# A float32 recommender layer on one core: step 0's loads dealt over two queues, step 1 pass by pass, bank adds placed one by one

## The chip, the cores and the metric

The kernel runs on one core of a Trainium2 chip. The metric is the device time of one execution in microseconds; the time before is the median of three runs.

## The reference

With x of 1024 x 2048, emb of 2048 x 512 and three weight matrices, all float32:

```
sum_emb     = x @ emb
sum_sq      = (x * x) @ (emb * emb)
interaction = 0.5 * (sum_emb * sum_emb - sum_sq)
h           = relu(interaction @ mlp1_w.T + mlp1_b)
out         = x @ linear_w.T + linear_b + h @ mlp2_w.T + mlp2_b
```

## The kernel before, in words

**Precision.** TensorE multiplies a 32-bit type of less precision than float32 (float32r). Each operand is therefore split into a leading part, a cast to that type (`sta_hi` for weights, `mov_hi` for x), and a rest, the difference to the original (`sta_lo`, `mov_lo`). A product is three matmuls: hi x hi, hi x lo, lo x hi. A "cast" below makes a leading part, a "rest" the difference. In most of the kernel ScalarE casts (`leading`, L367) and VectorE subtracts (`rest`, L500).

**Stages.** First x @ [emb | linear_w.T] is done in Strassen's manner: seven block products PA to PG of four steps each, 28 steps in all. Each step covers two tiles of 128 of the inner dimension and has 24 matmuls of 128x128 by 128x512 (4 banks x 2 tiles x 3 passes). Then 16 steps of squares (24 matmuls each) give sum_sq, and two small layers of a perceptron follow (L338). A product needs its two operand blocks or their sum or difference, which VectorE makes (`combine_w`, `combine_x`, L464 to L498): steps 8 to 11 (PC) need differences of two w blocks, which makes those loads twice as large, 1 MB.

**Rings.** The operands of step n stand in slot n % 3 of a ring. SyncE loads the raw weights of step n once the weights' rest of step n - 3 has been made (L203), and it issues all loads of x in between, in one program order: x of its own step first, then w, then a tile of the blocks A21 and A22 that are wanted from step 8 on (L217 to L228). ScalarE casts step n's operands once TensorE has ended step n - 3 (L372).

**Banks.** Four of the eight PSUM banks take a product's sum and the other four those of another (`BANK_SET`): PA 0, PB 1, PC 1, PE 0, PD 1, PF 0, PG 0. PA, PC, PE and PG are read out by ScalarE (`evict`, L384), PB, PD and PF are added onto results by VectorE (`evict`, L510 to L521, four adds of 128x512 at L520). PC uses the same banks as PB right behind it, so that step 8 waits bank by bank for PB's adds (L295), and step 24 in the same way for PF's. In VectorE's program the four adds of a product stand together, behind the rests of the second step after the product's end (L552): for PB that is behind the combinations for step 10 and the rests of step 9.

**The start.** Step 0 is taken apart so that TensorE can begin early. SyncE loads its two x tiles (L216, 256 KB each, rows of 2 KB) and goes on with step 1's x (L198) and weights (L210). ScalarE issues four loads of 128 KB with rows of 1 KB: emb tile 0, linT tile 0, emb tile 1, linT tile 1 (L421 to L424), then casts the weight pieces as they land (L426, L428, L430). VectorE casts x tile t (L527), makes the weights' rest (L529) and x's rest (L532), tile 0 before tile 1. TensorE runs tile 0 in three passes of four matmuls, hi x hi, w rest x hi, hi x x rest, and then tile 1 in the same way. Step 1 is an ordinary step: TensorE waits for both casts and both rests (L286 to L289) before its first matmul, since each bank takes all three kinds of matmul in turn.

The program's lines that the change touches: the loads at L215 and L421 to L424, TensorE's loop at L284, ScalarE's `leading` at L367, VectorE's `rest` at L500, `evict` at L510 and its loop at L535.

Of the kernel before, what the change touches and what calls it, by code (L numbers as in the profile page):

```python
# [5 lines left out]
F32 = mybir.dt.float32  # L6
# [12 lines left out]
STEPS = 4  # L19
# [14 lines left out]
def build(nc, xT, emb, linT, w1T, w2T, bias, outT):  # L34
# [12 lines left out]
    with ExitStack() as ctx:  # L47
# [41 lines left out]
        x0_lo_ready = sem("x0_lo_ready")  # L89
        w0_lo_ready = sem("w0_lo_ready")  # L90
# [103 lines left out]
        def _(sp):  # L194
# [20 lines left out]
            for t in range(2):  # L215
                sp.dma_start(x[:, A11 * 8 + t, :], xT[t, :, 0:NB]).then_inc(x0_loaded[t], 16)  # L216
# [39 lines left out]
        def _(pe):  # L256
# [27 lines left out]
            for n in range(1, SL_STEPS):  # L284
# [81 lines left out]
        def _(eng):  # L366
            def leading(n):  # L367
# [9 lines left out]
                nc.scalar.copy(sta_hi[:, slot(n):slot(n) + 2, :], w_source(n)).then_inc(w_hi_ready, 1)  # L377
                if i in (PC, PE_, PD, PF):
                    eng.wait_ge(x_combined, x_combinings(n))
                else:  # L380
                    eng.wait_ge(x_loaded[{PA: A11, PB: A12, PG: A22}[i]][j], 16)
                nc.scalar.copy(mov_hi[:, slot(n):slot(n) + 2, :], x_source(n)).then_inc(x_hi_ready, 1)  # L382
# [39 lines left out]
            eng.dma_start(w_raw[:, 0, NH:], linT[0, :, 0:NH]).then_inc(l0_loaded, 16)  # L422
            eng.dma_start(w_raw[:, 1, 0:NH], emb[1, :, 0:NH]).then_inc(w0_loaded, 16)
# [39 lines left out]
        def _(dve):  # L463
# [36 lines left out]
            def rest(n, w_src, x_src, w_tiles=2):  # L500
                dve.wait_ge(w_hi_ready, n)
                hi = sta_hi[:, slot(n):slot(n) + w_tiles, :].bitcast(F32)
                nc.vector.tensor_tensor(sta_lo[:, slot(n):slot(n) + w_tiles, :], w_src, hi, ALU.subtract  # L503
                                        ).then_inc(w_lo_ready, 1)
                dve.wait_ge(x_hi_ready, n)
                nc.vector.tensor_tensor(mov_lo[:, slot(n):slot(n) + 2, :], x_src,  # L506
                                        mov_hi[:, slot(n):slot(n) + 2, :].bitcast(F32), ALU.subtract
                                        ).then_inc(x_lo_ready, 1)

            def evict(i):  # L510
                for d in range(DT):
                    if d < DT - 1:
                        dve.wait_ge(bank_summed, i * (DT - 1) + d + 1)
                    else:
                        dve.wait_ge(step_done, (i + 1) * STEPS)
                    j = C_AT[i] + d % 2

                    dve.wait_ge(act_evicted, acts({PB: PA, PD: PE_, PF: PC}[i]))  # L518
                    to = (s if d < 2 else lin)[:, j, :]
                    nc.vector.tensor_tensor(to, to, psum[:, BANK_SET[i] * DT + d, :], ALU.add  # L520
                                            ).then_inc(dve_evicted, 1)  # L521
# [13 lines left out]
            for n in range(1, SL_STEPS + KT):  # L535
                if n + 1 < SL_STEPS:
                    combine_w(n + 1)
                    combine_x(n + 1)
                if n < SL_STEPS:
                    rest(n, w_source(n), x_source(n))  # L540
                else:
                    k = n - SL_STEPS
                    dve.wait_ge(e_sq_ready, k + 1)
                    dve.wait_ge(x_sq_ready, k + 1)
                    dve.wait_ge(w_hi_ready, n)
                    nc.vector.tensor_tensor(sta_lo[:, slot(n), :], eq_sq(k), sta_hi[:, slot(n), :].bitcast(F32),  # L546
                                            ALU.subtract).then_inc(w_lo_ready, 1)
                    dve.wait_ge(x_hi_ready, n)
                    nc.vector.tensor_tensor(mov_lo[:, slot(n):slot(n) + 2, :], xq_sq(k),  # L549
# [3 lines left out]
                if j == STEPS - 1 and i in (PB, PD, PF):  # L553
                    evict(i)
# [66 lines left out]
```

## Time and profile before

| | us |
|---|---|
| median of 3 runs | 298.39 (297.9 to 300.49) |
| profiled execution | 298.69 |
| its span in the profile | 296.9 |
| TensorE busy | 288.0 (97%) |
| VectorE busy | 166.0 (56%) |
| ScalarE busy | 136.5 (46%) |

The span is the time from the first to the last instruction in the profile; the execution's own time has 1.8 us around it. A busy matmul time of about 390 ns includes a pipelined tail that overlaps the next one: the pitch from start to start is what a matmul costs. Line numbers are those of the kernel. L258 is the helper through which all matmuls of the steps and the squares go, L341 that of the perceptron. In the rows PE is TensorE, PEld its weight load, DVE VectorE, ACT ScalarE, and SPq and ACTq are SyncE's and ScalarE's issues of transfers. The granted clock of TensorE was 1.0 throughout.

### The profile page before, as it was taken

Reading aid. Unit: us, or ns where it says so; the run is one execution under the profiler, and the core shown is the slowest. Engines: PE = TensorE matmul, PEld = TensorE weight load, DVE = VectorE, ACT = ScalarE, POOL = GpSimd, SP = SyncE. Lnnn points to the kernel's source line nnn. Section 1 sums busy time; section 2 is a strip of 40 time slices with the busy share of each in tenths; the row PEclk is TensorE's granted clock in tenths of the full one; section 3 lists DMA queues with packets and bytes.
Section 4 is the critical chain, followed back from the end, with each engine's and each line's share of the span. In section 5 each row is a group of like instructions: output and inputs, shape, how many; then the busy total and the mean of one; then the engine's idle time right before and its main releaser. Section 6 shows DMA issues by size and latency. Waiting matters only on the chain.

```text
span 296.9 us, 3222 instructions
## 1 busy us (share of the span) xinstructions
PE 288.0 (97%) x1267; PEld 235.6 (79%) x1267; DVE 166.0 (56%) x172; ACT 136.5 (46%) x167; POOL 0.2 (0%) x4
## 2 busy tenths in 40 slices
PE   6799999799999999999999999999999999999996
PEld 2588888588888888888888888888888888888885
DVE  2656369999757689977643242545332439322332
ACT  2536542445454442542565854947646414544000
POOL 0000000000000000000000000000000000000000
PEclk9999999999999999999999999999999999999999
DMA  6999988342322675229466354353420000000222
GB/s 214 373 373 372 365 295 245 100 140 72 121 94 81 200 210 182 79 99 301 196 250 245 108 180 137 120 181 125 138 76 1 0 0 2 1 0 0 79 100 106
DMA packets 31103, 44.26 MB, mean 149 GB/s; under 512 B 2288, under 2 KB 20976, under 8 KB 31088
## 3 DMA queue, kind: packets, MB, share of 16 engines
q1 hardware_dynamic: 30512, 43.53, 43.5%
q10 hardware_dynamic: 576, 0.52, 0.6%
q8 instruction: 10, 0.16, 0.2%
q14 instruction: 5, 0.04, 0.0%
HBM read 41.95 MB, written 2.10 MB: 148 GB/s over the span
## 4 chain that ended last, share of the span: by engine, by line
PE 81%; DMA 10%; DVE 3%; SPq 3%; issue 1%; ACT 1%; DVEq 0%; ACTq 0%
PE psum L258 66%; PE psum L341 15%; DMA w_raw<-linT 10%; SPq L210 2%; DVE sta_lo L503 2%; DVE sig L469 1%; ACT sta_hi L377 1%; DVE mov_lo L506 0%; SPq L198 0%; SPq L216 0%; DVE s L520 0%; DVE lin L587 0%; SPq L225 0%; DVE tau L498 0%; DVEq L518 0%
## 5 line engine op out<-in xcount | busy, mean ns | idle before, releaser
L258 PE MATMUL psum<-mov_hi,sta_hi 128*128 128x512 f32 x352 | 136.8, 391 | 4.8 <-DVE s L520 1.9
L258 PE MATMUL psum<-mov_hi,sta_lo 128*128 128x512 f32 x352 | 136.1, 389 | 0.0
L258 PE MATMUL psum<-mov_lo,sta_hi 128*128 128x512 f32 x352 | 136.0, 389 | 0.0
L258 PEld LDWEIGHTS psum<-mov_hi,sta_hi 128*128 128x128 f32 x352 | 66.0, 188 | 20.7 <-issue 2.5
L258 PEld LDWEIGHTS psum<-mov_hi,sta_lo 128*128 128x128 f32 x352 | 66.0, 188 | 14.2 <-DVE sta_lo L529 0.4
L258 PEld LDWEIGHTS psum<-mov_lo,sta_hi 128*128 128x128 f32 x352 | 66.1, 188 | 13.7
L546 DVE TENSOR_TENSOR sta_lo<-sig,sta_hi 128x512 fp32r<-128x512 f32 x16 | 11.1, 693 | 54.0 <-ACT sta_hi L419 54.0
L377 ACT CAST sta_hi<-w_raw 128x1024 fp32r<-128x1024 f32 x19 | 20.0, 1053 | 46.0 <-PE psum L258 38.1
L503 DVE TENSOR_TENSOR sta_lo<-w_raw,sta_hi 128x1024 fp32r<-128x1024 f32 x19 | 23.3, 1224 | 23.0 <-ACT sta_hi L377 23.0
L414 ACT ACTIVATE mov_hi<-x 128x1024 fp32r<-128x1024 f32 x16 | 17.0, 1060 | 30.8 <-PE psum L258 30.8
L506 DVE TENSOR_TENSOR mov_lo<-x,mov_hi 128x1024 fp32r<-128x1024 f32 x19 | 23.1, 1217 | 0.0
L382 ACT CAST mov_hi<-x 128x1024 fp32r<-128x1024 f32 x19 | 19.9, 1049 | 0.0
L377 ACT CAST sta_hi<-tau 128x1024 fp32r<-128x1024 f32 x8 | 8.4, 1053 | 24.2 <-PE psum L258 24.2
L549 DVE TENSOR_TENSOR mov_lo<-x,mov_hi 128x1024 fp32r<-128x1024 f32 x16 | 19.5, 1220 | 0.0
L412 ACT ACTIVATE x<-x 128x1024 f32<-128x1024 f32 x16 | 16.7, 1046 | 0.0
L587 DVE SCALAR_TENSOR_TENSOR lin<-psum,b_sb,lin 128x512 f32<-128x512 f32 (+1 forms) x9 | 6.2, 692 | 14.1 <-PE psum L341 14.1
L581 DVE TENSOR_TENSOR h_lo<-s,h_hi 128x512 fp32r<-128x512 f32 x8 | 5.5, 693 | 15.2 <-ACT h_hi L459 15.2
L341 PE MATMUL psum<-h_lo,w_hi 128*128 128x512 f32 (+1 forms) x36 | 13.2, 365 | 0.0
L341 PE MATMUL psum<-h_hi,w_lo 128*128 128x512 f32 (+1 forms) x36 | 13.2, 365 | 0.0
L341 PE MATMUL psum<-h_hi,w_hi 128*128 128x512 f32 (+1 forms) x36 | 13.2, 365 | 0.0
L341 PE MATMUL psum<-u_hi,w_hi 128*128 128x512 f32 x32 | 12.4, 389 | 0.0
L341 PE MATMUL psum<-u_lo,w_hi 128*128 128x512 f32 x32 | 12.4, 389 | 0.0
(49 smaller groups left out, 203.9 us busy)
## 6 DMA issues: line engine op xcount, KB each, us to landing
x<-xT SPq DMA_DIRECT2D x31, 512.0 KB, 7.0
w_raw<-emb SPq DMA_DIRECT2D x35, 256.0 KB, 2.9
w_raw<-linT SPq DMA_DIRECT2D x35, 256.0 KB, 4.4
sig<-emb SPq DMA_DIRECT2D x16, 256.0 KB, 3.4
outT<-lin SPq DMA_DIRECT2D x7, 256.0 KB, 2.0
w_raw<-w1T SPq DMA_DIRECT2D x1, 1024.0 KB, 5.3
w_raw<-w2T SPq DMA_DIRECT2D x1, 1024.0 KB, 7.5
x<-xT SPq DMA_DIRECT2D x2, 256.0 KB, 3.9
```

The lines of the kernel that those rows point to most:

```text
L210: sp.dma_start(w_part(n, op)[:, :, c0:c0 + NH], src[k:k + 2, :, nh * NH:(nh + 1) * NH].rearrange("a p n -> p a n")).then_inc(w_loaded[n % ...
L258: return nc.tensor.matmul(psum[:, bank, :], sta[:, st, d * P:(d + 1) * P], mov[:, mt, :], start=start, stop=stop, skip_group_check=skip)
L341: mm = nc.tensor.matmul(psum[:, bank, c0:c1], w[:, d, o * P:(o + 1) * P], m[:, at_ + d, c0:c1], start=d == 0 and p == 0, stop=d == DT - 1 ...
L377: nc.scalar.copy(sta_hi[:, slot(n):slot(n) + 2, :], w_source(n)).then_inc(w_hi_ready, 1)
L382: nc.scalar.copy(mov_hi[:, slot(n):slot(n) + 2, :], x_source(n)).then_inc(x_hi_ready, 1)
L412: nc.scalar.activation(xq_sq(k), xq_raw(k), ACT.Square).then_inc(x_sq_ready, 1)
L414: nc.scalar.activation(mov_hi[:, slot(n):slot(n) + 2, :], xq_raw(k), ACT.Square).then_inc(x_hi_ready, 1)
L503: nc.vector.tensor_tensor(sta_lo[:, slot(n):slot(n) + w_tiles, :], w_src, hi, ALU.subtract).then_inc(w_lo_ready, 1)
L506: nc.vector.tensor_tensor(mov_lo[:, slot(n):slot(n) + 2, :], x_src, mov_hi[:, slot(n):slot(n) + 2, :].bitcast(F32), ALU.subtract).then_inc ...
L546: nc.vector.tensor_tensor(sta_lo[:, slot(n), :], eq_sq(k), sta_hi[:, slot(n), :].bitcast(F32), ALU.subtract).then_inc(w_lo_ready, 1)
L549: nc.vector.tensor_tensor(mov_lo[:, slot(n):slot(n) + 2, :], xq_sq(k), mov_hi[:, slot(n):slot(n) + 2, :].bitcast(F32), ALU.subtract).then_ ...
L587: nc.vector.scalar_tensor_tensor(out=lin[:, j, c0:c1], in0=psum[:, bank, c0:c1], scalar=b_sb[:, 2, o:o + 1], in1=lin[:, j, c0:c1], op0=ALU ...
```

## The change

Four edits. (1) Step 0's loads: SyncE issues x tile 0, linT tile 0 and emb tile 1; ScalarE issues emb tile 0, x tile 1 and linT tile 1. (2) Step 1 runs in three passes of eight matmuls (hi x hi, w rest x hi, hi x x rest), each behind its own wait; the cast of its x moves from ScalarE to VectorE, with a semaphore of its own, `x1_hi_ready`, and ScalarE counts its next x cast double. (3) VectorE's adds of PB, PD and PF are split up: in the iteration in which they stood, add 0 goes behind the combination of w, add 1 behind that of x, add 2 behind the weights' rest and add 3 behind x's rest. (4) VectorE's loop is split at step 28; the operations of the squares are as before.

```diff
--- before.py
+++ after.py
@@ -212,8 +213,9 @@
                                      ).then_inc(w_loaded[n % RING], 16)
 
 
-            for t in range(2):
-                sp.dma_start(x[:, A11 * 8 + t, :], xT[t, :, 0:NB]).then_inc(x0_loaded[t], 16)
+            sp.dma_start(x[:, A11 * 8, :], xT[0, :, 0:NB]).then_inc(x0_loaded[0], 16)
+            sp.dma_start(w_raw[:, 0, NH:], linT[0, :, 0:NH]).then_inc(l0_loaded, 16)
+            sp.dma_start(w_raw[:, 1, 0:NH], emb[1, :, 0:NH]).then_inc(w0_loaded, 16)
             for n in range(1, SL_STEPS):
                 i, j = divmod(n, STEPS)
                 if i == PA:
@@ -281,7 +283,23 @@
                     mm = product(d, sta_hi, t, d, mov_lo, t)
             mm.then_inc(step_done, 1)
 
-            for n in range(1, SL_STEPS):
+
+            pe.wait_ge(w_hi_ready, 1)
+            pe.wait_ge(x1_hi_ready, 1)
+            for d in range(DT):
+                for t in range(2):
+                    product(d, sta_hi, slot(1) + t, d, mov_hi, slot(1) + t)
+            pe.wait_ge(w_lo_ready, 1)
+            for d in range(DT):
+                for t in range(2):
+                    product(d, sta_lo, slot(1) + t, d, mov_hi, slot(1) + t)
+            pe.wait_ge(x_lo_ready, 1)
+            for d in range(DT):
+                for t in range(2):
+                    mm = product(d, sta_hi, slot(1) + t, d, mov_lo, slot(1) + t)
+            mm.then_inc(step_done, 1)
+
+            for n in range(2, SL_STEPS):
                 i, j = divmod(n, STEPS)
                 pe.wait_ge(w_hi_ready, n)
                 pe.wait_ge(x_hi_ready, n)
@@ -375,11 +393,14 @@
                 else:
                     eng.wait_ge(w_loaded[n % RING], w_landed(n))
                 nc.scalar.copy(sta_hi[:, slot(n):slot(n) + 2, :], w_source(n)).then_inc(w_hi_ready, 1)
+                if n == 1:
+
+                    return
                 if i in (PC, PE_, PD, PF):
                     eng.wait_ge(x_combined, x_combinings(n))
                 else:
                     eng.wait_ge(x_loaded[{PA: A11, PB: A12, PG: A22}[i]][j], 16)
-                nc.scalar.copy(mov_hi[:, slot(n):slot(n) + 2, :], x_source(n)).then_inc(x_hi_ready, 1)
+                nc.scalar.copy(mov_hi[:, slot(n):slot(n) + 2, :], x_source(n)).then_inc(x_hi_ready, 2 if n == 2 else 1)
 
             def evict(i):
                 if i == PA:
@@ -419,8 +440,7 @@
                 nc.scalar.activation(sta_hi[:, slot(n), :], eq_raw(k), ACT.Square).then_inc(w_hi_ready, 1)
 
             eng.dma_start(w_raw[:, 0, 0:NH], emb[0, :, 0:NH]).then_inc(e0_loaded, 16)
-            eng.dma_start(w_raw[:, 0, NH:], linT[0, :, 0:NH]).then_inc(l0_loaded, 16)
-            eng.dma_start(w_raw[:, 1, 0:NH], emb[1, :, 0:NH]).then_inc(w0_loaded, 16)
+            eng.dma_start(x[:, A11 * 8 + 1, :], xT[1, :, 0:NB]).then_inc(x0_loaded[1], 16)
             eng.dma_start(w_raw[:, 1, NH:], linT[1, :, 0:NH]).then_inc(w0_loaded, 16)
             eng.wait_ge(e0_loaded, 16)
             nc.scalar.copy(sta_hi[:, 0, 0:NH], w_raw[:, 0, 0:NH]).then_inc(w0_hi_ready, 1)
@@ -497,28 +517,32 @@
                     out, a, b = w_part(n, 0), w_part(n, 0), tau_part(j)
                 nc.vector.tensor_tensor(out, a, b, ALU.subtract).then_inc(w_combined, 1)
 
-            def rest(n, w_src, x_src, w_tiles=2):
+            def rest_w(n, source):
                 dve.wait_ge(w_hi_ready, n)
-                hi = sta_hi[:, slot(n):slot(n) + w_tiles, :].bitcast(F32)
-                nc.vector.tensor_tensor(sta_lo[:, slot(n):slot(n) + w_tiles, :], w_src, hi, ALU.subtract
+                hi = sta_hi[:, slot(n):slot(n) + 2, :].bitcast(F32)
+                nc.vector.tensor_tensor(sta_lo[:, slot(n):slot(n) + 2, :], source, hi, ALU.subtract
                                         ).then_inc(w_lo_ready, 1)
-                dve.wait_ge(x_hi_ready, n)
-                nc.vector.tensor_tensor(mov_lo[:, slot(n):slot(n) + 2, :], x_src,
-                                        mov_hi[:, slot(n):slot(n) + 2, :].bitcast(F32), ALU.subtract
+
+            def rest_x(n, source):
+                if n == 1:
+                    dve.wait_ge(x1_hi_ready, 1)
+                else:
+                    dve.wait_ge(x_hi_ready, n)
+                hi = mov_hi[:, slot(n):slot(n) + 2, :].bitcast(F32)
+                nc.vector.tensor_tensor(mov_lo[:, slot(n):slot(n) + 2, :], source, hi, ALU.subtract
                                         ).then_inc(x_lo_ready, 1)
 
-            def evict(i):
-                for d in range(DT):
-                    if d < DT - 1:
-                        dve.wait_ge(bank_summed, i * (DT - 1) + d + 1)
-                    else:
-                        dve.wait_ge(step_done, (i + 1) * STEPS)
-                    j = C_AT[i] + d % 2
-
-                    dve.wait_ge(act_evicted, acts({PB: PA, PD: PE_, PF: PC}[i]))
-                    to = (s if d < 2 else lin)[:, j, :]
-                    nc.vector.tensor_tensor(to, to, psum[:, BANK_SET[i] * DT + d, :], ALU.add
-                                            ).then_inc(dve_evicted, 1)
+            def evict(i, d):
+                if d < DT - 1:
+                    dve.wait_ge(bank_summed, i * (DT - 1) + d + 1)
+                else:
+                    dve.wait_ge(step_done, (i + 1) * STEPS)
+                j = C_AT[i] + d % 2
+
+                dve.wait_ge(act_evicted, acts({PB: PA, PD: PE_, PF: PC}[i]))
+                to = (s if d < 2 else lin)[:, j, :]
+                nc.vector.tensor_tensor(to, to, psum[:, BANK_SET[i] * DT + d, :], ALU.add
+                                        ).then_inc(dve_evicted, 1)
 
             nc.vector.memset(zeros[:], 0.0).then_inc(zeros_ready, 1)
 
@@ -532,26 +556,39 @@
                 nc.vector.tensor_tensor(mov_lo[:, t, :], x[:, A11 * 8 + t, :], mov_hi[:, t, :].bitcast(F32),
                                         ALU.subtract).then_inc(x0_lo_ready, 1)
 
-            for n in range(1, SL_STEPS + KT):
+
+            dve.wait_ge(x_loaded[A11][1], 16)
+            nc.vector.tensor_copy(mov_hi[:, slot(1):slot(1) + 2, :], x_source(1)).then_inc(x1_hi_ready, 1)
+            rest_w(1, w_source(1))
+            rest_x(1, x_source(1))
+
+            for n in range(2, SL_STEPS):
+
+                i, j = divmod(n - 2, STEPS)
+                ended = j == STEPS - 1 and i in (PB, PD, PF)
                 if n + 1 < SL_STEPS:
                     combine_w(n + 1)
+                if ended:
+                    evict(i, 0)
+                if n + 1 < SL_STEPS:
                     combine_x(n + 1)
-                if n < SL_STEPS:
-                    rest(n, w_source(n), x_source(n))
-                else:
-                    k = n - SL_STEPS
-                    dve.wait_ge(e_sq_ready, k + 1)
-                    dve.wait_ge(x_sq_ready, k + 1)
-                    dve.wait_ge(w_hi_ready, n)
-                    nc.vector.tensor_tensor(sta_lo[:, slot(n), :], eq_sq(k), sta_hi[:, slot(n), :].bitcast(F32),
-                                            ALU.subtract).then_inc(w_lo_ready, 1)
-                    dve.wait_ge(x_hi_ready, n)
-                    nc.vector.tensor_tensor(mov_lo[:, slot(n):slot(n) + 2, :], xq_sq(k),
-                                            mov_hi[:, slot(n):slot(n) + 2, :].bitcast(F32), ALU.subtract
-                                            ).then_inc(x_lo_ready, 1)
-                i, j = divmod(n - 2, STEPS)
-                if j == STEPS - 1 and i in (PB, PD, PF):
-                    evict(i)
+                if ended:
+                    evict(i, 1)
+                rest_w(n, w_source(n))
+                if ended:
+                    evict(i, 2)
+                rest_x(n, x_source(n))
+                if ended:
+                    evict(i, 3)
+
+            for n in range(SL_STEPS, SL_STEPS + KT):
+                k = n - SL_STEPS
+                dve.wait_ge(e_sq_ready, k + 1)
+                dve.wait_ge(x_sq_ready, k + 1)
+                dve.wait_ge(w_hi_ready, n)
+                nc.vector.tensor_tensor(sta_lo[:, slot(n), :], eq_sq(k), sta_hi[:, slot(n), :].bitcast(F32),
+                                        ALU.subtract).then_inc(w_lo_ready, 1)
+                rest_x(n, xq_sq(k))
                 if n == SL_STEPS + 6:
                     dve.wait_ge(w1_hi_ready, 1)
                     nc.vector.tensor_tensor(w1_lo[:], w_raw[:, 0:DT, :], w1_hi[:].bitcast(F32), ALU.subtract
```

## Rows read from the trace of the kernel before

**Rows 1.** Page: the head, and TensorE's line of section 1.
```profile
span 296.9 us, 3222 instructions
...
PE 288.0 (97%) x1267; PEld 235.6 (79%) x1267; DVE 166.0 (56%) x172; ACT 136.5 (46%) x167; POOL 0.2 (0%) x4
```

**Rows 2.** Chain that ended last, its last large piece: start, us, what.
```profile
54.25 196.12 PE psum L258 x864
```

**Rows 3.** Timeline of TensorE: start, us, what [idle before <-releaser].
```profile
4.66 0.94 PE L258 MATMUL psum<-mov_hi,sta_hi 128*128 128x512 f32 x2 [0.31 <-ACT sta_hi L426]
...
7.22 0.97 PE L258 MATMUL psum<-mov_hi,sta_lo 128*128 128x512 f32 x3
...
12.18 1.07 PE L258 MATMUL psum<-mov_lo,sta_hi 128*128 128x512 f32 x4
14.06 0.47 PE L258 MATMUL psum<-mov_hi,sta_hi 128*128 128x512 f32 x1 [0.81 <-DVE mov_lo L506]
...
52.00 0.39 PE L258 MATMUL psum<-mov_hi,sta_lo 128*128 128x512 f32 x1
54.25 0.47 PE L258 MATMUL psum<-mov_hi,sta_hi 128*128 128x512 f32 x1 [1.86 <-DVE s L520]
```

**Rows 4.** Timeline of ScalarE (ACT), then of VectorE (DVE), 7 to 17 us.
```profile
9.52 0.62 ACT L430 CAST sta_hi<-w_raw 128x512 fp32r<-128x512 f32 x1 [3.08 <-DMA w_raw<-linT]
10.36 1.06 ACT L377 CAST sta_hi<-w_raw 128x1024 fp32r<-128x1024 f32 x1 [0.21 <-DMA w_raw<-linT]
...
7.68 0.42 DVE L527 CAST mov_hi<-x 128x512 fp32r<-128x512 f32 x1
...
12.59 1.22 DVE L506 TENSOR_TENSOR mov_lo<-x,mov_hi 128x1024 fp32r<-128x1024 f32 x1
...
15.53 1.22 DVE L506 TENSOR_TENSOR mov_lo<-x,mov_hi 128x1024 fp32r<-128x1024 f32 x1
```

**Rows 5.** Three lines' step 0 loads: the issues, and their time to landing.
```profile
L216 SPq DMA_DIRECT2D x<-xT x2: 382/400/417, 0.7 to 1.2; - x2
...
DMA to landing us min/median/max: 3.2/3.9/4.7
L422 ACTq DMA_DIRECT2D w_raw<-linT x1: 459/459/459, 1.2 to 1.2; - x1
...
DMA to landing us min/median/max: 4.9/4.9/4.9
L424 ACTq DMA_DIRECT2D w_raw<-linT x1: 474/474/474, 2.1 to 2.1; - x1
...
DMA to landing us min/median/max: 7.4/7.4/7.4
```

**Rows 6.** Windows of all engines; last stand granted clock, DMA share, GB/s.
```profile
8.00:12.00 4.00, 3.04 (x14) 2.22 (x13) 1.93 (x4) 2.26 (x3) 0.00 (x0) 1.00 1.09 367
36.00:40.00 4.00, 4.00 (x20) 3.30 (x19) 0.53 (x1) 2.00 (x2) 0.00 (x0) 1.00 1.08 361
```

**Rows 7.** Timeline of VectorE, 39 to 57 us.
```profile
39.47 1.23 DVE L498 TENSOR_TENSOR tau<-w_raw 128x1024 f32<-128x1024 f32 x1 [4.78 <-DMA w_raw<-linT]
...
48.87 1.23 DVE L498 TENSOR_TENSOR tau<-w_raw 128x1024 f32<-128x1024 f32 x1 [0.23 <-DMA w_raw<-linT]
...
53.42 1.28 DVE L520 TENSOR_TENSOR s<-s,psum 128x512 f32<-128x512 f32 x2
...
55.81 1.22 DVE L498 TENSOR_TENSOR tau<-w_raw 128x1024 f32<-128x1024 f32 x1
```

**Rows 8.** The chain again, 43 to 49 us: SyncE's issues for step 10.
```profile
43.00 0.37 SPq L210
...
44.43 4.42 DMA w_raw<-linT
```

**Rows 9.** VectorE at step 22's weight combination; then section 6 of the page.
```profile
112.85 1.23 DVE L498 TENSOR_TENSOR w_raw<-w_raw 128x1024 f32<-128x1024 f32 x1 [0.44 <-DMA w_raw<-linT]
...
w_raw<-linT SPq DMA_DIRECT2D x35, 256.0 KB, 4.4
```

More of the change, by code:

```diff
@@ L89, in build @@
         x0_lo_ready = sem("x0_lo_ready")
+        x1_hi_ready = sem("x1_hi_ready")
         w0_lo_ready = sem("w0_lo_ready")
```

## Prediction, before the changed kernel was run

> **What bounds the kernel now.** I read the page's head first, then the chain that ended last, then TensorE's own timeline, because with TensorE busy for 97% of the span the only thing to win is time in which it does not start a matmul [rows 1]. The chain's last large piece shows that from 54.25 us on TensorE is released by nothing but itself: 864 matmuls in 196.12 us, so one every 0.227 us [rows 2], and the perceptron's behind them follow in the same way. A step of 24 matmuls is therefore worth 24 x 0.227 = 5.45 us. In the timeline the reader is to see the only places before that where the pitch breaks [rows 3]. Step 0 starts at 4.66; its last four matmuls start at 12.18 and it could have handed over at 12.18 + 4 x 0.227 = 13.09. Step 1 starts at 14.06. Then 168 matmuls (steps 1 to 7) follow without a break to 52.00, TensorE could go on at 52.23, but starts step 8 at 54.25: 2.02 us for a bank that VectorE (L520) had not added yet. So before 54.25 TensorE loses 3.0 us inside step 0 (24 matmuls take 13.09 - 4.66 = 8.43 instead of 5.45), 0.97 between steps 0 and 1, and 2.02 ahead of step 8: 6 us, the most that could be won. After that the change can win nothing; it can only lose.
>
> The second thing to see is who sets VectorE's time near 50 us. The transfers run at 367 GB/s at 8 us and still at 361 up to 40 us [rows 6]; VectorE sits idle for 4.78 us until the last weights of step 8 land at 39.45, and from 39.47 on it works without a real pause (0.23 us) beyond the evictions [rows 7]. That is a chain of bytes, not of TensorE.
>
> **The change, part by part.**
>
> *Step 0's loads.* Before, the two x tiles and then step 1's x stood on SyncE's queue, the four weight pieces on ScalarE's. Landings, issue plus latency [rows 5]: x tile 0 at 0.73 + 3.2 = 3.9, x tile 1 at 1.18 + 4.7 = 5.9; second piece on ScalarE's queue (linT 0) at 1.16 + 4.9 = 6.1, fourth (linT 1) at 2.13 + 7.4 = 9.5, so the third about 7.8. Each queue thus delivers one small transfer per 1.7 to 2.0 us, whether it has rows of 1 KB or 2 KB. In the new order linT 0 is second on SyncE's queue (about 6.0, as before), x tile 1 second on ScalarE's (about 5.9, as before), emb 1 third on SyncE's and linT 1 third on ScalarE's: about 7.8 instead of 9.5, bounds 7.0 (its rivals now have 1 KB rows too) and 9.5. Nothing changes in tile 0: ScalarE casts linT 0 on its landing, VectorE's rests follow, and TensorE's second pass starts at 7.22 [rows 3, 4]. From there 20 matmuls are left; VectorE casts x tile 1 at 7.68 as before, ScalarE casts weight tile 1 at 7.8 to 8.4, the two rests take 2 x 0.65 more, so to about 9.8, while TensorE asks for the first pass of tile 1 at about 9.1, for the weights' rest at 10.0 and for x's rest at 10.9. All hidden: step 0 ends at 7.22 + 20 x 0.227 + 0.2 (slow first ones) = 11.9 instead of 13.09. If linT 1 lands at 9.5 after all, it ends at 13.1.
>
> *Step 1 by passes.* The first pass (8 matmuls) needs only the two casts. Step 1's weights are at the end of a queue whose bytes are the same, so they land at 10.3 as before; ScalarE's cast runs 10.36 to 11.42 [rows 4]. VectorE casts x itself: one 128x1024 at twice the 0.42 us of the 128x512 row, 0.85 us, between about 9.8 and 10.7, in its idle time. The weights' rest runs 11.44 to 12.67 and x's rest 12.59 to 13.81 as before; they are asked for at 11.9 + 1.8 = 13.7 and 15.5. So step 1 starts at 11.9 instead of 14.06: 2.15 us won here. ScalarE loses a cast of 1.05 us there and is early by nothing, since step 2's weights land at 13.3. Step 2 then wants its x rest at 11.9 + 5.45 = 17.35, and has it at 16.75 [rows 4]. SyncE's stream is not moved: its loads for step 4 and on wait for the same weight rests, and are far ahead of the bytes. The two extra issues ahead of step 1's x cost SyncE 0.9 us, the one taken away gives 0.45 back; under a stream that has 8 us of loads waiting in it I set that at nothing, with bounds of -0.9 and +0.9 us, the issues' own time won or lost in full.
>
> *Bank adds one by one.* Before, all four adds of pass PB stood behind eight 128x1024 operations from 44 us on; the first began at 53.42 and TensorE at 54.25, so 0.83 us after an add begins its bank is usable [rows 3, 7]. An operation takes VectorE's place for (53.42 - 48.87)/4 = 1.14 us, an add for (55.81 - 53.42)/4 = 0.60. New order from the row at 48.87: weight combination, add 0 at 50.01, x combination, add 1 at 51.75, weights' rest, add 2 at 53.49, x rest, add 3 at 55.23; the next operation at 55.83, as before. Banks usable at 50.84, 52.58, 54.32 and 56.06. All sums they wait for are older. TensorE, 2.15 us earlier, is free at 52.23 - 2.15 = 50.1. It takes bank 0 at 50.84, is done with six matmuls (1.36) at 52.2, bank 1 at 52.58 to 53.94, bank 2 at 54.32 to 55.68, bank 3 at 56.06 to 57.45. Step 9 starts at 57.45 instead of 54.25 + 5.45 + 0.07 = 59.77: **2.3 us won in all**, not 2.15 + 2.02.
>
> *Why the two don't add.* VectorE's start at 48.87 hangs on a landing at 44.43 + 4.42 = 48.85, of loads whose issues begin at 43.00, released by the weights' rest of step 7, the third operation behind 39.47 (39.47 + 3 x 1.14), and so behind the combination that waited to 39.47 for bytes [rows 7, 8]. TensorE's earlier start moves none of these. Bounds of the start's part: with no gain at the start the same sum gives banks asked for at 52.2, 53.6, 54.9 and 56.3 and an end at 57.7: 2.1 us. So the start is worth 0.2 us by the end of step 8, and the adds carry the rest. Every microsecond by which the stream of bytes slips costs one.
>
> *The other adds (PD, PF).* VectorE now parks at adds 0 to 2 until TensorE has summed the bank, with combinations and rests behind it, and SyncE's loads behind those. At PD it is ready for add 0 at about 112.85 + 1.14 - 2.3 = 111.7 [rows 9]; step 19 starts at 54.25 + 0.07 + 11 x 5.45 - 2.3 = 112.0, so bank 0 is summed at about 113.4: a stall of 1.7 us that was none. Behind it stand a combination, a rest and two more adds, and the x rest of step 21 is done at about 118.8, wanted at 122.9: 4 us of cover. The load that the weights' rest releases then has some 7 us to its use and takes 4.4 in the median [rows 9]. At PF only the rests of step 25 queue up behind adds 0 to 2 (x's done at about 140, wanted at 144.7). I cost this at nothing; uncovered, it would be 1.7 us.
>
> The profiled execution took 298.69 us, 1.8 beside its span of 296.9; the median of the runs is 298.39, 0.3 below. I take the gain off the median: 298.39 - 2.3 = **296.1 us**.
>
> **A rule weighed.** On the rows alone, linT 1 comes 1.7 us sooner because it is third and not fourth on its queue [rows 5]. The Trainium skill (DMA: Bandwidth & Descriptors, section "Issuing engines are not separate DMA queues") speaks against this: all run on the same 16 engines, so that dealing loads out saves only the issuing. By it the start would win the 0.95 us of the later bound, the sum would be the third rival's, and the first rival would shrink to 3.0 us. The same page's "Queues, rings and completion order" has each engine take turns between queues by packet; the equal pace of 1 KB and 2 KB rows agrees, and by that the sum is mine.
>
> **The rivals.**
> *Both gains add.* If VectorE's chain starts 1.9 us sooner too (the bytes of step 8 land sooner, or the wait at 48.87 goes), 2.15 + 2.02 = 4.2 us: 294.2. For it: only 0.23 us of wait at 48.87. Against: full queue to 40 us, VectorE without pause behind it.
> *The stream slips (the slower end).* Two more 128 KB loads stand ahead of step 1's x on SyncE's queue. If each takes a turn of 1.8 us, as ScalarE's did, and not its share of 0.35 us at 370 GB/s, all that follows lands 2 x 1.45 = 2.9 us later, VectorE's chain too, and the sum is 2.3 - 2.9 = -0.6: 299.0. It decides from a slip of 2.3 us on. Against: from 8 us, with both queues still in use, the total ran at its full 367 GB/s [rows 6].
> *The start doesn't do what it says.* A load lands late, the adds alone work: 2.1 us, 296.3; it can't be told from the forecast by time, only in the trace.
>
> **Chances.** A measurement tells about 1% (3 us) from no change. Forecast, with the third rival in it, 0.69 (own range 295.2 to 297.2, stream -0.9 to +0.9 us); both gains 0.17; slip 0.08; another loss or gain 0.06. Range over them: 294.3 to 297.9. Faster by over 1% (under 295.4): the second case and a tail of the first, 0.24. Slower by over 1% needs a slip of 5.3 us: 0.04. Within 1%: 0.72.
>
> **What would show it.** Right: ScalarE casts weight tile 1 near 7.8; step 1 starts near 11.9; VectorE's first combination still at 39.5 and the one before add 0 at 48.9; in step 8 TensorE pauses four times for L520-like adds, about 0.7 and three times 0.4 us; no pause after. Wrong: the combination at 39.5 has moved by over 0.5 us, step 2 or step 7 (x rest at 44.1, wanted at 44.6) waits, or TensorE pauses at a step 20 to 25.

## The result and the profile after

The changed kernel takes 296.29 us (median of 11 runs, 295.89 to 296.85). The kernel before took 299.7 us in 11 runs beside it, and the ratio is 0.9904 with a 95% interval of 0.9883 to 0.9925. The forecast was 296.1. The median of before is not the 298.39 of its first three runs: its executions fall into two groups, which the section on the experiments takes up.

The profiled execution took 296.16 us. The head of its page and TensorE's line (against [rows 1]):

```profile
span 294.4 us, 3222 instructions
...
PE 289.0 (98%) x1267; PEld 235.3 (80%) x1267; DVE 166.3 (56%) x173; ACT 135.7 (46%) x166; POOL 0.2 (0%) x4
```

The span is 2.5 us shorter. The timeline of TensorE shows where, at the places of [rows 3] (start, us, what, [idle before <-releaser]):

```profile
11.22 0.98 PE L260 MATMUL psum<-mov_hi,sta_hi 128*128 128x512 f32 x3
...
43.89 0.39 PE L260 MATMUL psum<-mov_hi,sta_lo 128*128 128x512 f32 x1
44.40 0.47 PE L260 MATMUL psum<-mov_hi,sta_hi 128*128 128x512 f32 x1
...
49.70 0.39 PE L260 MATMUL psum<-mov_hi,sta_lo 128*128 128x512 f32 x1
50.62 0.47 PE L260 MATMUL psum<-mov_hi,sta_hi 128*128 128x512 f32 x1 [0.53 <-DVE s L544]
...
51.84 0.39 PE L260 MATMUL psum<-mov_hi,sta_lo 128*128 128x512 f32 x1
52.26 0.50 PE L260 MATMUL psum<-mov_hi,sta_hi 128*128 128x512 f32 x1
...
55.28 0.39 PE L260 MATMUL psum<-mov_hi,sta_lo 128*128 128x512 f32 x1
55.73 0.50 PE L260 MATMUL psum<-mov_hi,sta_hi 128*128 128x512 f32 x1
```

Step 1 starts at 11.22, 2.8 us earlier than the 14.06 of this profile of before (other executions with the old start have it at 13.25 to 13.5, others with the new one, at a full clock, at 10.97 to 11.69). Step 7 then waits 0.3 us (44.40 instead of 44.12) for the rest of its x, and step 8 takes its four banks at 50.62, 52.26, 53.99 and 55.73, each behind a short pause: 0.7, 0.2, 0.2 and 0.2 us over the pitch of 0.227. With six matmuls from 55.73, step 9 starts at 57.2 instead of 59.8. All that was won at the start and at the adds has become 2.5 us there, and in all the steps and squares behind it no start-to-start distance is out of pitch.

The timeline of VectorE over the same stretch, against [rows 7]:

```profile
39.51 1.23 DVE L518 TENSOR_TENSOR tau<-w_raw 128x1024 f32<-128x1024 f32 x1 [5.08 <-DMA w_raw<-linT]
...
48.65 1.23 DVE L518 TENSOR_TENSOR tau<-w_raw 128x1024 f32<-128x1024 f32 x1
49.79 0.68 DVE L544 TENSOR_TENSOR s<-s,psum 128x512 f32<-128x512 f32 x1
50.39 1.22 DVE L489 TENSOR_TENSOR sig<-x 128x1024 f32<-128x1024 f32 x1
51.52 0.68 DVE L544 TENSOR_TENSOR s<-s,psum 128x512 f32<-128x512 f32 x1
52.12 1.22 DVE L523 TENSOR_TENSOR sta_lo<-tau,sta_hi 128x1024 fp32r<-128x1024 f32 x1
53.26 0.68 DVE L544 TENSOR_TENSOR lin<-lin,psum 128x512 f32<-128x512 f32 x1
...
54.99 0.68 DVE L544 TENSOR_TENSOR lin<-lin,psum 128x512 f32<-128x512 f32 x1
55.59 1.22 DVE L518 TENSOR_TENSOR tau<-w_raw 128x1024 f32<-128x1024 f32 x1
```

The combination at 39.5 has not moved, although TensorE is 2.8 us earlier, and from there VectorE works without a gap: its operations follow at 1.14 us, its adds at 0.60, and the operation behind the last add stands at 55.59 (55.81 before). Before, the first add stood at 53.42.

The start is where the sizes were off. Timeline of ScalarE, against [rows 4], and VectorE's cast of step 1's x:

```profile
5.18 0.41 ACT L448 CAST sta_hi<-w_raw 128x256 fp32r<-128x256 f32 x1 [0.54 <-DMA w_raw<-linT]
6.90 0.62 ACT L450 CAST sta_hi<-w_raw 128x512 fp32r<-128x512 f32 x1 [1.32 <-DMA w_raw<-linT]
10.12 1.05 ACT L395 CAST sta_hi<-w_raw 128x1024 fp32r<-128x1024 f32 x1 [2.59 <-DMA w_raw<-linT]
...
8.77 0.69 DVE L561 CAST mov_hi<-x 128x1024 fp32r<-128x1024 f32 x1
```

linT 0 is there at 5.2 instead of 6.0, the last weight piece at 6.9 instead of 9.5, step 1's weights at 10.1 instead of 10.3.

### The profile page after: what moved, and what is told of

Same layout as the page of the kernel before. It is cut to its first block, busy times and chain, and to the rows that moved or that the text cites. A ratio compares the mean times of both kernels' runs of the same rounds, so it can differ in the third digit from the quotient of the medians.

```text
span 294.4 us, 3222 instructions
## 1 busy us (share of the span) xinstructions
PE 289.0 (98%) x1267; PEld 235.3 (80%) x1267; DVE 166.3 (56%) x173; ACT 135.7 (46%) x166; POOL 0.2 (0%) x4
## 4 chain that ended last, share of the span: by engine, by line
PE 80%; DMA 9%; DVE 6%; SPq 3%; issue 1%; ACT 1%; DVEq 0%; ACTq 0%
PE psum L260 65%; PE psum L359 15%; DMA w_raw<-linT 9%; DVE sta_lo L523 2%; SPq L211 2%; DVE sig L489 1%; DVE mov_lo L532 1%; ACT sta_hi L395 1%; DVE lin L544 0%; DVE s L544 0%; DVE tau L518 0%; SPq L199 0%; SPq L227 0%; DVE lin L624 0%; SPq L218 0%
## 5 line engine op out<-in xcount | busy, mean ns | idle before, releaser
L395 ACT CAST sta_hi<-w_raw 128x1024 fp32r<-128x1024 f32 x19 | 20.0, 1052 | 49.8 <-PE psum L260 35.3
L403 ACT CAST mov_hi<-x 128x1024 fp32r<-128x1024 f32 x18 | 18.9, 1049 | 0.0
L359 PE MATMUL psum<-u_hi,w_lo 128*128 128x512 f32 x32 | 12.4, 389 | 0.0
```

Source lines behind the costliest of these rows:

```text
L359: mm = nc.tensor.matmul(psum[:, bank, c0:c1], w[:, d, o * P:(o + 1) * P], m[:, at_ + d, c0:c1], start=d == 0 and p == 0, stop=d == DT - 1 ...
```

## The experiments

The theory to test: TensorE's end of step 8 is set by VectorE's chain, which hangs on the bytes that land ahead of step 8's weights, so the start's gain is given back and only the adds' placement counts. The rival: both gains are real and something else took one of them. Times are medians; a ratio is to the kernel before, run on the same chip. The e runs, then b_again to d_oldloads, then d_joint and d_onequeue were made on three different chips, on which the faster executions of the kernel before lie at 297.9 to 298.4, 298.3 to 299.1 and 298.0 to 298.6 us: a difference between times of two chips is uncertain by a few tenths of a microsecond.

| kernel | start changed | adds one by one | six x loads later | us | ratio (95%) |
|---|---|---|---|---|---|
| changed kernel | yes | yes | no | 296.29 | 0.9904 (0.9883 to 0.9925) |
| e1_adds_only | no | yes | no | 296.25 | 0.9895 (0.9856 to 0.9933) |
| e2_start_only | yes | no | no | 300.74 | 1.005 (1.0023 to 1.0076) |
| b_defer | no | no | yes | 295.90 | 0.9891 (0.9859 to 0.9924) |
| s_defer | yes | no | yes | 295.41 | 0.9874 (0.9841 to 0.9906) |
| e3_defer | yes | yes | yes | 293.78 | 0.9806 (0.977 to 0.9842) |

### The two parts by themselves

e1_adds_only is the kernel before with VectorE's new loop alone:

```diff
                 if n + 1 < SL_STEPS:
                     combine_w(n + 1)
+                if ended:
+                    evict(i, 0)
+                if n + 1 < SL_STEPS:
                     combine_x(n + 1)
+                if ended:
+                    evict(i, 1)
...
-                    evict(i)
+                    evict(i, 3)
```

> The kernel before with the adds placed one by one and nothing else. Theory (VectorE's chain from the bytes of step 8 on sets the end of step 8, the start hardly counts): 2.1 us under before, ratio 0.993, step 8 starts at 52.2 and step 9 near 57.7. Rival (both gains count in full): 2.0 us here too, but then the start alone must bring 3 us in the next run.

Measured: 296.25 us, the changed kernel's time to within 0.04, so the adds alone bring all that the change brings. In its profiled execution TensorE stood at only one add, the last, and for 0.1 us:

```profile
55.43 0.39 PE L258 MATMUL psum<-mov_hi,sta_lo 128*128 128x512 f32 x1
55.78 0.50 PE L258 MATMUL psum<-mov_hi,sta_hi 128*128 128x512 f32 x1
```

Step 1 had started at 13.50 there, and TensorE's own pace from there meets VectorE's chain at the end of step 8. Behind a start at 14.06, as in the profile of before, it would end about half a microsecond later (an estimate from the pitch).

e2_start_only is the changed kernel with the four adds together:

```diff
-                if ended:
-                    evict(i, 0)
...
                 if ended:
-                    evict(i, 3)
+                    for d in range(DT):
+                        evict(i, d)
```

> The changed kernel with PB's, PD's and PF's four adds together again where they stood; the dealt loads and step 1 by passes stay. Theory: step 1 starts 2.8 us earlier (near 11.2), and TensorE gives all of it back ahead of step 8, which still starts near 54.25 behind the add at 53.4: gap of about 5 us, time as before, ratio 0.999 to 1.001. Rival (gains add): 2.8 us faster, ratio 0.990.

Measured: 300.74 us. The start alone isn't worth nothing, it is slower by 0.5%. The first half of the theory holds: TensorE stands ahead of step 8 until 54.66. The profiled execution reached that place only at 51.4, since part of its step 0 had run at half the clock; what was not expected at all is what follows the pause. Timeline of TensorE, then windows of the same execution (busy us and count of each engine; last the granted clock, DMA share and GB/s):

```profile
51.20 0.39 PE L260 MATMUL psum<-mov_hi,sta_lo 128*128 128x512 f32 x1
54.66 0.47 PE L260 MATMUL psum<-mov_hi,sta_hi 128*128 128x512 f32 x1 [3.07 <-DVE s L544]
```

```profile
40.00:51.00 11.00, 11.00 (x51) 9.09 (x50) 10.48 (x10) 4.11 (x4) 0.00 (x0) 1.00 0.79 250
...
56.00:59.00 3.00, 3.00 (x9) 2.37 (x8) 3.00 (x4) 0.21 (x1) 0.00 (x0) 0.54 0.02 5
59.00:62.00 3.00, 3.00 (x15) 2.47 (x14) 3.00 (x4) 0.00 (x0) 0.00 (x0) 1.00 0.37 94
```

Before the pause and from 59 us on the granted clock is 1.00, the level of 2.4 GHz. Between 56 and 59 it is 0.54, nearly all of it at 1.2 GHz, and only 9 matmuls start in 3 us, where later 15 do. The drop comes behind a pause of 3.2 us. All ten runs of this kernel, 300.07 to 301.13 us, had a granted clock of 0.987 to 0.994. Of the 2.0 us by which this span, 298.9, exceeds that of before, 0.4 come ahead of step 8 (VectorE's first add starts at 53.83 instead of 53.42, behind a load that landed later) and the other 1.6 in the stretch at half clock.

### The two groups of the kernel before

Beside e1 to e4 the kernel before ran 19 times: seven times at 297.9 to 298.4 us and twelve times at 299.8 to 300.5, nothing between. The upper twelve all had a granted clock of 0.987 to 0.994 over the run, six of the lower seven 0.999 or 1.0. On the two other chips, with 7 and 13 runs, it is alike: no run over 299.1 us had a granted clock above 0.994. One more profiled execution of the unchanged kernel (b_again) was to show where the clock falls.

> The kernel before, unchanged, looked at once more. Its executions fall in two groups, near 298.2 and near 300.2 us. Theory: the upper group is a clock that drops to 1.2 GHz right behind TensorE's pause of about 2 us ahead of step 8; an execution of that group shows a granted clock of 0.994 or less, a stretch of half clock of 3.4 us after 54 us, and some 1.6 to 2 us more span. Rival: the upper group waits longer for transfers, with the clock at 1.0 after 54 us. An execution of the lower group tells nothing.

It fell in the upper group, 300.12 us with a span of 298.3. Windows of that execution, then the same window of the execution of before that the prediction read:

```profile
51.00:54.20 3.20, 0.68 (x4) 0.22 (x2) 3.20 (x5) 1.99 (x2) 0.00 (x0) 0.95 0.48 163
54.20:57.60 3.40, 3.35 (x9) 2.70 (x10) 3.40 (x5) 1.06 (x1) 0.00 (x0) 0.54 0.32 107
57.60:61.00 3.40, 3.40 (x16) 2.81 (x15) 3.40 (x4) 0.00 (x0) 0.00 (x0) 1.00 0.12 33
```

```profile
54.20:57.60 3.40, 3.35 (x15) 2.79 (x16) 3.40 (x5) 1.28 (x2) 0.00 (x0) 1.00 0.35 119
```

And TensorE's timeline at the pause:

```profile
51.30 0.39 PE L258 MATMUL psum<-mov_hi,sta_lo 128*128 128x512 f32 x1
54.26 0.77 PE L258 MATMUL psum<-mov_hi,sta_hi 128*128 128x512 f32 x1 [2.57 <-DVE s L520]
54.82 0.63 PE L258 MATMUL psum<-mov_lo,sta_hi 128*128 128x512 f32 x1
55.24 0.63 PE L258 MATMUL psum<-mov_hi,sta_lo 128*128 128x512 f32 x1
```

Step 8 starts at 54.26, as in the other execution (54.25), so the transfers and VectorE were not late. But matmuls follow at 0.43 us instead of 0.227 to 57.6: 9 instead of 15 in 3.4 us, 6 x 0.227 = 1.4 us lost, which is the difference of the spans, 298.3 - 296.9. This is the theory, and for this execution the rival falls. Step 1 had started earlier in it (at 13.32; the cast of its weights began at 9.43 instead of 10.36), so that TensorE's pause was 2.7 us and not 2.0. One profiled execution shows what the upper group is; that its other members are the same rests on their times and clocks. In the profile of the changed kernel the pause is cut into pieces of at most 0.7 us and the clock stays at 1.00. Two of its 11 runs had 0.994 and 0.993, and took 296.21 and 296.85 us: whatever lowered their clock brought no second group, and all 11 lie within 1 us.

### The bytes ahead of step 8's weights

e3_defer moves six x loads of 512 KB behind the weights that are wanted sooner, on top of the changed kernel:

```diff
-                if 2 <= n < 2 + 2 * STEPS:
-                    load_x((A21, A22)[n % 2], (n - 2) // 2)
+                if n in (2, 3):
+                    load_x((A21, A22)[n % 2], 0)
+                if n in (8, 9, 10):
+                    load_x(A21, n - 7)
+                    load_x(A22, n - 7)
```

> The changed kernel with six x loads of 512 KB (A21 and A22, pairs 1 to 3) moved behind the weights of step 8, 9 and 10. Theory: step 8's weights land 4 x 1.36 = 5.4 us sooner, VectorE's chain starts near 34 instead of 39.5, TensorE has no pause from step 1 to the end, step 9 starts near 54.9 instead of 57.1; 2.3 us under the changed kernel, ratio to before near 0.982. Rival (something else, such as ScalarE or PSUM, sets step 8): no change against the changed kernel.

Measured: 293.78 us, 2.5 under the changed kernel, and the fastest version of this study. VectorE's timeline and all of TensorE's waits (engine, line, waited for: us in total, times, longest):

```profile
34.19 1.23 DVE L521 TENSOR_TENSOR tau<-w_raw 128x1024 f32<-128x1024 f32 x1 [2.37 <-DMA w_raw<-linT]
```

```profile
PE psum L273 <- DVE zeros L550: 1.2, 1, 1.2
PE psum L263 <- ACT sta_hi L449: 0.4, 1, 0.4
PE psum L263 <- ACT sta_hi L451: 0.2, 1, 0.2
```

The combination for step 8 starts at 34.19 instead of 39.51, 5.3 us earlier for four loads fewer ahead of it, and TensorE waits for nothing behind step 0. So 5.3 us of an earlier landing are worth only 2.5: from there on TensorE's own pace is the limit.

e4_slip is the opposite, one more load ahead of them:

```diff
-                if 2 <= n < 2 + 2 * STEPS:
+                if 2 <= n < 2 + 2 * STEPS and n != 8:
                     load_x((A21, A22)[n % 2], (n - 2) // 2)
+                if n == 6:
+                    load_x(A21, 3)
```

> The changed kernel with the x load A21 pair 3 moved from behind step 8's weights to ahead of them: 512 KB more in the stream before they land. Theory: landing, VectorE's chain and the end all move by 1.36 us; 1.4 us slower than the changed kernel, ratio to before near 0.996. Rival: within 0.3 us of the changed kernel, since TensorE has slack.

Measured: 297.82 us, ratio 0.9932 (0.9911 to 0.9953), 1.5 us over the changed kernel. The combination starts 1.44 us later, and TensorE now stands twice behind VectorE's chain, ahead of step 7 for the rest of its x and ahead of step 8 for the first add:

```profile
40.95 1.23 DVE L520 TENSOR_TENSOR tau<-w_raw 128x1024 f32<-128x1024 f32 x1 [6.45 <-DMA w_raw<-linT]
```

```profile
45.84 0.47 PE L262 MATMUL psum<-mov_hi,sta_hi 128*128 128x512 f32 x1 [1.62 <-DVE mov_lo L534]
...
52.66 0.47 PE L262 MATMUL psum<-mov_hi,sta_hi 128*128 128x512 f32 x1 [1.10 <-DVE s L546]
```

This profiled execution was the slowest of the ten (298.16 us, 2.0 over that of the changed kernel); the landing that VectorE awaits near 50 us came later by another 0.56. Both directions together show the chain: later bytes ahead of step 8's weights are paid about one for one (1.44 us of landing, 1.5 of time in the median), earlier ones are worth something until TensorE no longer waits.

The same deferral without the changed adds, first on the kernel before (b_defer), then with the changed start (s_defer):

> The kernel before with only the six x loads (A21 and A22, pairs 1 to 3) moved behind the weights of steps 8, 9 and 10. Theory (step 8's pause is VectorE's chain behind the bytes of step 8): the first add starts near 50 instead of 53.4, no pause ahead of step 8 with the adds still together, no half clock behind it: 296.2 us in every run. Rival (the adds' placement itself makes the pause): time as before.

> The deferred loads together with the changed start, the four adds together. Theory: step 8 is wanted near 49.1 and the first add starts near 50.2, so a pause of 1.9 us comes back: 295.7 us, or 297.3 where the clock drops behind it. Rival (with the bytes out of the way the adds' placement is worth nothing): 293.8, as with all three.

b_defer came to 295.90 us and its four runs lie within 0.5 us. TensorE's waits have no line for an add any more: a few changed lines in SyncE's order of loads do for the kernel before what the adds' placement does. s_defer came to 295.41 us: with the start earlier TensorE reaches step 8 at 49.8 and waits to 51.06.

```profile
51.06 0.47 PE L263 MATMUL psum<-mov_hi,sta_hi 128*128 128x512 f32 x1 [1.13 <-ACT sta_hi L398]
```

The profile names a cast of ScalarE as the releaser, but that cast starts at 49.96, once step 7 has ended, and so is step 10's. VectorE's first add starts at 50.23, and 50.23 + 0.83 is 51.06, the same 0.83 us from add to bank as before: it is the add again. This wait is 1.3 us long; with the adds one by one as well (e3_defer, on another chip) the time is 1.6 lower. What an edit is worth thus hangs on the others: the adds or the deferral alone bring the kernel before to about 296, and the start brings nothing alone, 0.5 us on top of the deferral and, with the adds one by one there too, what the next section measures.

### What the start is made of

With the deferred loads nothing takes the start's gain back, so its parts can be priced there. In each, one part of e3_defer is changed. They ran on other chips than e3_defer.

d_oldloads puts step 0's loads back:

```diff
-            sp.dma_start(x[:, A11 * 8, :], xT[0, :, 0:NB]).then_inc(x0_loaded[0], 16)
-            sp.dma_start(w_raw[:, 0, NH:], linT[0, :, 0:NH]).then_inc(l0_loaded, 16)
-            sp.dma_start(w_raw[:, 1, 0:NH], emb[1, :, 0:NH]).then_inc(w0_loaded, 16)
+            for t in range(2):
+                sp.dma_start(x[:, A11 * 8 + t, :], xT[t, :, 0:NB]).then_inc(x0_loaded[t], 16)
...
-            eng.dma_start(x[:, A11 * 8 + 1, :], xT[1, :, 0:NB]).then_inc(x0_loaded[1], 16)
+            eng.dma_start(w_raw[:, 0, NH:], linT[0, :, 0:NH]).then_inc(l0_loaded, 16)
+            eng.dma_start(w_raw[:, 1, 0:NH], emb[1, :, 0:NH]).then_inc(w0_loaded, 16)
```

> The changed kernel with deferred loads, step 0's loads as before. Theory: the last weight piece lands at 9.5 instead of 6.9, step 1 starts near 13.1 instead of 11.0; with nothing behind to give it back, 2.1 us more than the deferred kernel: 295.9. Rival (the start is hidden anyway): 293.8.

Measured: 295.03 us (294.54 to 295.7), so the new order of loads is worth about 1.25 us and not 2.1; the direction is the theory's, the size isn't. The profiled execution, which took 295.45 us, did start step 1 at 13.06, 2.1 later than e3_defer, though the last weight piece was there at 9.0 and not 9.5. Part of that isn't the loads':

```profile
7.48 1.91 PE L262 MATMUL psum<-mov_hi,sta_lo 128*128 128x512 f32 x4
9.19 1.31 PE L262 MATMUL psum<-mov_lo,sta_hi 128*128 128x512 f32 x4
10.34 1.07 PE L262 MATMUL psum<-mov_hi,sta_hi 128*128 128x512 f32 x4
```

Four matmuls from 7.48 on start 0.43 us apart, the pace of the stretches at half clock, although the record of the granted clock reads 1.00 there. In b_defer tile 1 starts 0.76 behind the start of the cast of its weights; the same from 9.02 gives 9.8 instead of 10.34, so about half a microsecond of the 2.1 is the slow stretch (an estimate). Two of the other three executions took 294.5 to 294.6 us: this start varies from one execution to the next.

d_joint takes step 1 as a whole again, with its x cast by ScalarE:

```diff
-            pe.wait_ge(w_hi_ready, 1)
-            pe.wait_ge(x1_hi_ready, 1)
-            for d in range(DT):
...
-            for n in range(2, SL_STEPS):
+            for n in range(1, SL_STEPS):
```

> The kernel with deferred loads, adds one by one and dealt loads (293.8 us), but step 1 as before: all four operand parts awaited, passes mixed, its x cast by ScalarE. Theory: x's rest of step 1 is done near 13.5 (weights land near 9.8 to 10.1, two casts of 1.0 and two rests of 1.14 to 1.2 in a chain), step 1 starts near 13.6 instead of 11.0 and nothing gives it back: 2.6 us more, 296.4. Rival (step 1's passes only shift the waiting into the step): 293.8.

Measured: 296.27 us, 2.5 more, as expected. TensorE's longest wait is the one that step 1 by passes removes:

```profile
PE psum L262 <- DVE mov_lo L513: 2.5, 1, 2.5
```

Here too there are two groups: seven of the ten runs took 295.9 to 296.4 us at a granted clock of 1.0, three took 297.7 to 298.0 at 0.994. The profiled execution is one of the seven, so that the three lost their clock behind this pause is likely and not shown.

d_onequeue issues all six loads of step 0 from SyncE in the order of use:

```diff
             sp.dma_start(x[:, A11 * 8, :], xT[0, :, 0:NB]).then_inc(x0_loaded[0], 16)
+            sp.dma_start(w_raw[:, 0, 0:NH], emb[0, :, 0:NH]).then_inc(e0_loaded, 16)
             sp.dma_start(w_raw[:, 0, NH:], linT[0, :, 0:NH]).then_inc(l0_loaded, 16)
+            sp.dma_start(x[:, A11 * 8 + 1, :], xT[1, :, 0:NB]).then_inc(x0_loaded[1], 16)
             sp.dma_start(w_raw[:, 1, 0:NH], emb[1, :, 0:NH]).then_inc(w0_loaded, 16)
+            sp.dma_start(w_raw[:, 1, NH:], linT[1, :, 0:NH]).then_inc(w0_loaded, 16)
```

> The kernel with deferred loads (293.8 us), but all six loads of step 0 issued by SyncE alone, in the order of use: x 0, emb 0, linT 0, x 1, emb 1, linT 1. Theory (the order of use counts, the second queue saves only the issuing): emb 0 is issued 0.43 us and linT 1 about 1.4 us later, both still land within 0.5 us of before; 0.2 to 0.5 us more, 294.0 to 294.3. Rival (two queues bring more than one while they start up): linT 1 lands 1.5 us or more later and the time is 1 us or more up, 294.8 or more.

Measured: 294.80 us (293.69 to 295.89), 1.0 more in the median; four runs that spread over 2.2 us don't settle the size. In the profiled execution (294.71 us) step 1 starts at 12.06, against 10.97 in e3_defer. The timeline of ScalarE tells why:

```profile
6.65 0.62 ACT L453 CAST sta_hi<-w_raw 128x512 fp32r<-128x512 f32 x1 [1.13 <-DMA w_raw<-linT]
10.96 1.04 ACT L401 CAST sta_hi<-w_raw 128x1024 fp32r<-128x1024 f32 x1 [3.69 <-DMA w_raw<-linT]
```

Step 0's last weight piece is there at 6.65, no later than from two queues (7.00 in e3_defer, 6.90 in the changed kernel). So the rival's reason, that two queues carry more, falls, although the time is the one that it gave, and so does mine for a small loss: what is late is step 1's weights, 10.96 instead of 9.84, since SyncE issues them 1.4 us later. The second queue saves issuing time, for the loads behind step 0's. The Trainium skill (DMA: Bandwidth & Descriptors, "Issuing engines are not separate DMA queues") says just this; the trace agrees with 6.65 against 7.00. The order of use, which either form has, is left as what brings the earlier landing; no run changes it alone.

## Why the prediction was right, point by point

**What bounds the kernel, and why the gains don't add.** Right, and shown: e1 equals the changed kernel, e2 gains nothing, e3 and e4 move the end by 2.5 and 1.5 us through the order of the x loads alone. VectorE's operations stand within 0.3 us of where the sum put them (adds at 49.79, 51.52, 53.26, 54.99 against 50.01, 51.75, 53.49, 55.23), and TensorE takes the banks 0.2 to 0.3 us earlier. Of that, 0.2 is the transfer that VectorE awaited near 48.9: it was there by 48.65, without a wait. The rest is the time from an add's start to the bank, 0.83 us at the first bank as in the sum and 0.74 at the other three. The last three pauses are therefore 0.2 us each and not 0.4; the first matmuls behind a pause are slower in exchange, six take 1.45 us instead of 1.36.

**Step 0's loads.** Right in direction, with a wrong reason for the size. The term that was off is the landing of the second and third pieces, 5.2 and 6.9 instead of 6.0 and 7.8 (I had put 7.0 as the bound); six profiles with the new order and two queues have the third at 6.7 to 7.0, the second anywhere from 4.9 to 5.9. I took a turn of 1.7 to 2.0 us for each small transfer on a queue. d_onequeue shows that there is no such turn: of six in a row on one queue the last is usable at 6.65. The rule weighed in the prediction holds for the landings, but the 0.95 us that I derived from it doesn't: the loads were not only dealt out, they also got another order. All six are now issued before step 1's x (the last at 1.64 us, step 1's x at 2.10); before, step 1's x went out at 1.64 and the last of the six at 2.13. The start won 2.8 us between the two profiles, forecast 2.15; over all profiles old and new starts lie 1.6 to 3.1 apart, so the one pair doesn't show a wrong total. The sum forgave it, since the start hardly counted.

**VectorE's cast of step 1's x.** 0.69 us, not 0.85: I doubled the 0.42 us of half its size, and its fixed part with it. The two rows give 0.27 us for 512 more columns and so some 0.15 us that doesn't grow.

**Step 7.** I had it clear by 0.5 us; with the start 0.7 earlier than forecast it waits 0.3. Named in the list of what to look for, and harmless, as step 8 still had to wait 0.7 for its first bank.

**The other adds.** As forecast: VectorE parks at PD and PF, and TensorE's pitch never breaks there. The timeline of VectorE at PD ([rows 9] before) and PF:

```profile
111.60 1.23 DVE L518 TENSOR_TENSOR w_raw<-w_raw 128x1024 f32<-128x1024 f32 x1 [1.74 <-DMA w_raw<-linT]
113.22 0.69 DVE L544 TENSOR_TENSOR s<-s,psum 128x512 f32<-128x512 f32 x1 [0.39 <-PE psum L260]
...
117.30 1.22 DVE L532 TENSOR_TENSOR mov_lo<-x,mov_hi 128x1024 fp32r<-128x1024 f32 x1
...
134.98 0.69 DVE L544 TENSOR_TENSOR s<-s,psum 128x512 f32<-128x512 f32 x1 [2.22 <-PE psum L260]
```

The stall at PD is 0.4 us and not 1.7, because the weights of step 22 landed later than I had let them; the x rest of step 21 ends at 118.5 against 118.8 in the sum. PF's stalls are 2.2 us at add 0 and 0.7 at add 1, which I had not priced; the cover held.

**What the prediction did not have.** The clock. The profile of before that it read had a granted clock of 1.0 throughout, and its pause of 2.0 us was costed as 2.0 us. About half of the executions of before lie in the upper group, where, as b_again shows, the pause at this place brings half a clock on top. Against the lower group the gain is 2.1 us, close to the forecast 2.3; against the upper it is 3.7. The effect as a ratio, 1.0%, lies above the 0.8% forecast for this reason. That the time came out to 0.2 us is in part luck: I took the gain off 298.39, the median of three runs of which two happened to be of the lower group; off the 299.7 of 11 runs the same gain would have given 297.4, outside my own range. The slower rival should have been a pause made longer by the earlier start, with the clock falling behind it, as e2_start_only shows; of the slipping stream no run gave a sign.

## What to carry to other kernels

When TensorE waits behind another engine's chain, follow that chain back to what starts it before adding gains: here it began with a landing 14 us before the first late add, and the order in which loads are issued was worth as much as placing the adds (each alone about 296 us) and another 2.5 us on top of the whole change (293.78). An earlier start ahead of an unmoved limit only makes one pause longer, and on TensorE a longer pause can cost more than itself. Look at several executions of the kernel before, with their clocks, before subtracting from its median.

## What the runs showed of the hardware

- The granted clock fell to 1.2 GHz behind a single pause in an otherwise busy stretch: behind 3.2 us in e2_start_only and 2.7 us in b_again, and not behind the 2.0 us of the first profile of before, the 1.8 and 1.3 us of e4_slip, the 1.3 us of s_defer or the pieces of up to 0.7 us of the changed kernel. The stretch at half clock cost 1.4 us in b_again. The pause's length alone doesn't decide: the profiled execution of d_joint kept its clock behind 2.65 us.
- A half clock costs nothing where a wait behind it takes the loss up. e1_adds_only was profiled with a granted clock of 0.994 (0.50 between 8 and 10 us, in step 0) and took 296.16 us, as a run of it with a clock of 1.0 did (296.17); step 1 still started at 13.50, ahead of the 14.06 of before. So the granted clock of a whole run doesn't say whether it lost time.
- Six loads of 128 and 256 KB, issued one behind the other on one queue, landed as soon as from two queues (the last was usable at 6.65 us, against 7.00).
